# First attention: the maxima turned one step earlier, the first group's rows loaded eight at a time, and the last batch's projections placed between the first maxima

### Which function is being tuned?

```python
def _L0_attn_ref(x, w_qkv, w_proj, b_proj):
    B, N, C = x.shape                      # 4, 1024, 128
    H, D = 16, C // 16
    scale = D ** (-0.5)
    qkv = grouped_linear(x, w_qkv, None).reshape(B, N, 3, H, D)
    qkv = jnp.transpose(qkv, (2, 0, 3, 1, 4))
    q, k, v = (qkv[0] * scale, qkv[1], qkv[2])
    attn = jnp.einsum('bhnd,bhmd->bhnm', q, k)
    attn = jax.nn.softmax(attn, axis=-1)
    out = jnp.einsum('bhnm,bhmd->bhnd', attn, v)
    out = jnp.transpose(out, (0, 2, 1, 3)).reshape(B, N, C)
    return grouped_linear(out, w_proj, b_proj)
```

### What was edited?

Three things are changed. The turn of a half's maxima is issued behind step 4 or 12 instead of behind step 5 or 13. The first group's stack is loaded by the function that loads the others, 18 loads of eight partitions and four heads each, in place of 24 loads of one head each, and its first maximum waits for all of them. The projections of the last batch (four query and key halves, then the values in two halves) are issued behind the first six maxima instead of ahead of them.

```diff
-    if rel == 0 and s == 5:
+    if rel == 0 and s == 4:
         uses += [("turn", 0, 1, 0)]
     if rel == 0 and s == 9:
         uses += [("out", 0, 0, 0)]
-    if rel == 0 and s == 13 and nxt:
+    if rel == 0 and s == 12 and nxt:
         uses += [("turn", 1, 0, 0)]
...
-            for h in range(HG):
-                rows = slice(h * D0, (h + 1) * D0)
-                for i in range(3):
-                    at = slice(3 * i * D0, 3 * (i + 1) * D0)
-                    sp.dma_start(qst[at, 0, h, :], parts_dram[0, i, rows, :].unsqueeze(0).broadcast_to([3, D0, N]))\
-                      .then_inc(head_loaded[min(h, 1)], 16)
-                    sp.dma_start(kst[at, 0, h, :], parts_dram[1, :, rows, :]).then_inc(head_loaded[min(h, 1)], 16)
-            for w in range(2):
-                store_parts(sp, 0, w, own, P)
-            sp.wait_ge(parts_stored[0], 64)
-            sp.wait_ge(rows_filled, 2)
-
             def load_stack(g, u):
...
+            load_stack(0, 0)
+            for w in range(2):
+                store_parts(sp, 0, w, own, P)
+            sp.wait_ge(parts_stored[0], 64)
+            sp.wait_ge(rows_filled, 2)
...
-            for b in range(B):
-                pe.wait_ge(xcm_loaded[min(b, 1)], 16)
-                for w, done in ((0, q_done), (1, k_done)):
...
+            def project(b, w, t):
+                bank = (6 - 2 * w) if b else 2 * w
+                if t == 0:
+                    if w == 0:
+                        pe.wait_ge(xcm_loaded[min(b, 1)], 16)
+                        wait(pe, v_evac, 2 * b if b > 1 else 0)
+                    elif b:
+                        pe.wait_ge(k_evac if b > 1 else v_evac, b - 1 if b > 1 else 2)
+                mm = pe.matmul(PS[:, bank + t, :], wq_bd[:, w * C:(w + 1) * C],
+                               xcm[:, b * N + 512 * t:b * N + 512 * t + 512], start=True, stop=True)
+                if t == 1:
+                    mm.then_inc(k_done if w else q_done, 1)
+
+            def project_values(b, half):
+                if half == 0:
+                    wait(pe, q_evac, b)
+                for t in range(4 * half, 4 * half + 4):
...
+                if half == 1:
+                    mm.then_inc(v_done, 1)
+            for b in range(B - 1):
+                for w in range(2):
+                    for t in range(2):
+                        project(b, w, t)
+                for half in range(2):
+                    project_values(b, half)
...
-                    if half == 0 and k % 4 == 0:
-                        if isinstance(it, int) and it == 0 and u == 0:
-                            pe.wait_ge(head_loaded[min(h, 1)], 18 * 16 if h else 6 * 16)
-                        elif k == 0:
-                            pe.wait_ge(stack_loaded[u], it * LOADS + (LOADS if u else 0))
+                    if half == 0 and k == 0:
+                        pe.wait_ge(stack_loaded[u], it * LOADS + LOADS)
...
             for k in range(16):
                 for i in range(2):
                     max_half(0, 0, 0, k, i, k, ring_bank(k, True))
+                if k < 4:
+                    project(B - 1, k // 2, k % 2)
+                elif k < 6:
+                    project_values(B - 1, k - 4)
```

More of the change, by code:

```diff
@@ L317, in network_kernel @@
         (upper_ready, lower_ready) = sems("upper_ready lower_ready")
-        head_loaded = [sem(f"head_loaded{i}") for i in range(2)]
         (rows_filled, vaug_ready) = sems("rows_filled vaug_ready")
@@ L1163, in _ @@
                                    start=True, stop=True)
-                mm.then_inc(v_done, 1)
+                if half == 1:
[6 more added lines that the diff above has]
+                    project_values(b, half)
             def max_half(it, u, half, k, i, used, bank):
```

### What does the profiler show before the change?

The page is one execution under the profiler, slowest core; times in us unless marked ns, Lnnn a source line. Parts: engine busy times, 40 slices in busy tenths (PEclk is TensorE's granted clock), DMA queues, the critical chain, the costliest instruction groups (busy, mean ns, idle before and its releaser), DMA issues.

```text
span 2263.6 us, 42649 instructions
## 1 busy us (share of the span) xinstructions
PE 1876.5 (83%) x13296; PEld 1013.3 (45%) x13296; DVE 1529.6 (68%) x2882; ACT 1260.6 (56%) x3168; POOL 887.8 (39%) x857
## 2 busy tenths in 40 slices
PE   7999898997999998708985775999988879898793
PEld 2222232232322322608873542666665546666562
DVE  4777676775767883424555657888875468888566
ACT  2566565665666676405554433777762357777431
POOL 3422000000000000574543325889871078899412
PEclk8899999998999999659997996999998889999897
DMA  3434333233234311312211011111110011111000
GB/s 101 91 93 90 49 55 52 43 51 47 46 47 68 49 25 35 115 53 60 59 57 52 19 56 43 29 31 29 28 25 0 0 24 29 28 28 28 15 0 38
DMA packets 103947, 101.19 MB, mean 45 GB/s; under 512 B 16568, under 2 KB 77112, under 8 KB 103288
## 3 DMA queue, kind: packets, MB, share of 16 engines
q1 hardware_dynamic: 99448, 90.36, 19.3%
q0 software_dynamic: 4352, 8.95, 1.1%
HBM read 43.10 MB, written 39.26 MB: 36 GB/s over the span
## 4 chain that ended last, share of the span: by engine, by line
PE 49%; POOL 14%; DVE 11%; issue 10%; ACT 7%; DMA 5%; SPq 1%; POOLq 0%; DVEq 0%; ACTq 0%
PE PS L1203 9%; PE PS L1216 9%; PE PS L1177 8%; POOL rqk L832 4%; POOL qkr L838 3%; PE PS L1336 3%; PE PS L1515 3%; POOL xbuf L773 3%; DVE mneg L1552 3%; DMA qst<-max_dram 2%; PE PS L1344 2%; ACT pbuf L1075 2%; PE PS L1523 2%; DMA max_dram<-mT 2%; POOL qkr L844 2%
## 5 line engine op out<-in xcount | busy, mean ns | idle before, releaser
L1552 DVE TENSOR_REDUCE mneg<-PS 128x1 f32<-128x1024 f32 x512 | 603.9, 1220 | 217.5 <-PE PS L1177 217.4
L893 ACT ACTIVATE probs<-PS 128x512 f32<-128x512 f32 x1024 | 534.0, 602 | 295.6 <-PE PS L1203 275.4
L1203 PE MATMUL PS<-qst,kst 75*128 75x512 bf16 x1024 | 398.3, 394 | 53.4 <-DMA qst<-max_dram 25.5
L1177 PE MATMUL PS<-kst,qst 72*128 72x512 bf16 x1024 | 402.5, 398 | 14.2 <-DVE mneg L1552 9.8
L704 POOL CAST mparts<-mneg 128x16 bf16<-128x16 f32 x32 | 6.3, 196 | 747.4 <-DVE mneg L1552 747.4
L1216 PE MATMUL PS<-probs,vaug 128*32 128x512 f32 x2048 | 281.8, 623 | 0.1
L1203 PEld LDWEIGHTS PS<-qst,kst 75*128 75x128 bf16 x1024 | 101.9, 100 | 324.2 <-ACT probs L893 163.0
L1075 ACT ACTIVATE pbuf<-PS,nb 128x128 f32<-128x128 f32 x512 | 183.4, 388 | 67.6 <-DVE nb L1859 67.6
L832 POOL TENSOR_TENSOR rqk<-rin,neghalf 128x16 f32<-128x16 f32 x64 | 208.9, 3264 | 5.3
L1427 PE MATMUL PS<-wl,hs 128*128 128x512 f32 x384 | 187.7, 625 | 8.4 <-DVE prod L1847 4.2
L1177 PEld LDWEIGHTS PS<-kst,qst 72*128 72x128 bf16 x1024 | 100.6, 100 | 137.2 <-DVE mneg L1552 38.1
(11 more groups left out here) (243 smaller groups left out, 3289.5 us busy)
## 6 DMA issues: line engine op xcount, KB each, us to landing
xbuf<-zeros SPq DMA_DIRECT2D x32, 645.0 KB, 8.0
veven<-vodd SPq DMA_DIRECT2D x129, 128.0 KB, 2.3
qst<-parts_dram SPq DMA_DIRECT2D x135, 64.0 KB
kst<-parts_dram SPq DMA_DIRECT2D x135, 64.0 KB
xt<-xbuf SPq DMA_DIRECT2D x72, 64.5 KB
parts_dram<-parts SPq DMA_DIRECT2D x6, 768.0 KB, 4.3
wpk<-in_moe_w SPq DMA_DIRECT2D x16, 256.0 KB, 4.8
yg<-ybuf SPq DMA_DIRECT2D x16, 256.0 KB, 3.1
```

Source lines behind the costliest of these rows:

```text
L893: act.activation(probs[:, s % 2, h, :], PS[:, score_bank(u, s, h), :], ACT.Exp).then_inc(exp_done, 1)
L1177: mm = pe.matmul(PS[:, bank + i, :], qst[0:TERMS, u, h, qt * P:(qt + 1) * P], kst[0:TERMS, u, h, i * 512:i * 512 + 512], start=True, stop= ...
L1203: pe.matmul(PS[:, score_bank(u, s, h), :], kst[0:SROWS, u, h, kt * P:(kt + 1) * P], qst[0:SROWS, u, h, 512 * half:512 * half + 512], start ...
L1552: dve.tensor_reduce(mneg[:, half, k:k + 1], PS[:, bank:bank + 2, :].rearrange("p a b -> p (a b)"), AX.X, ALU.max, negate=True).then_inc(ri ...
```

### How fast was the old version?

| | us |
|---|---|
| median of three runs | 2266.44 (2266.26 to 2272.83) |
| profiled execution, its time | 2265.42 |
| its span | 2263.6 |
| TensorE busy | 1876.5 (83%) |
| VectorE busy | 1529.6 (68%) |
| ScalarE busy | 1260.6 (56%) |
| mean granted TensorE clock | 0.913 of full |
| row maxima, line 1552, each | 1.22 |
| score matmuls, line 1203, idle before, ended by the load of the maxima | 25.5 |

### Faster or slower?

Faster: a run takes 1.0% less time than it did.

| | before | after |
|---|---|---|
| median | 2266.8 us (2266.26 to 2272.83, 4 runs) | 2244.98 us (2242.18 to 2246.08, 4 runs) |
| span of the profiled execution | 2263.6 us | 2240.3 us |
| first addition behind the attention (VectorE, x_tm) | 904.96 us | 882.32 us |

The ratio is 0.9896 with a 95% interval of 0.9877 to 0.9915. Of the 23.3 us by which the span is shorter, 22.6 us are gained before the attention ends.

A forecast was written before the change was run, and what follows sets the result against it. The prediction took TensorE to bound the attention stage, 75 to 900 us. From 2266.4 us it took 24 us for the turn and 6 us for the start, giving 2236 us, range 2227 to 2250.

The forecast's parts named there:

- The turn: Attention half groups: turning the maxima one step sooner removes nearly all TensorE waits for reloaded maxima, a gain of 24 us.
- The start: Before the first turn: regrouped loads and moved projections bring it to about 51 us instead of 57.66, a 6 us gain.
- the first group's eighteen loads: At the kernel's start: eighteen loads issue in 6 us, so everything has landed at about 30 us.
- the forecast's own slots: First group's maxima: six slots of about 1.4 us and ten of 1.2 us put the first turn at about 51 us.
- The rival: First group's loads, a follow-up's theory: the store beside them delays them; held back, first maximum at 29 to 31 us.
- The projections: Last batch, at the start: 5.6 us of projections leave the path ahead of the maxima and come between them.

### Why the prediction held in sum and failed at the start

**The main cause.** The kernel is faster because the maxima are turned one step sooner. With that alone the ratio is 0.9914 (0.988 to 0.9947), against 0.9896 (0.9877 to 0.9915) for the whole change; with the new start alone it is 1.0005 (0.998 to 1.0029). Before, TensorE waited 25.5 us in 31 waits for maxima that came back through DRAM, 0.5 to 0.95 us in 29 of them; now it waits 0.4 us in all. The trace of the kernel with the turn alone shows 0.7 us. Since TensorE had no slack elsewhere, each wait that went made its half group shorter: 0.77 us on average in 26 of them, 20.0 us together.

**The turn was forecast at 24 us, and the mechanism was right.** By the trace it brought more: from the first turned maxima to the end of the attention the changed kernel is 28.7 us faster, and the kernel with the turn alone 25.9 us. GpSimd has split the maxima 0.9 us before TensorE wants them (89.47 against 90.39), and the reload has about 2 us of slack. The forecast added waits alone. Two things on top of them worked against each other, and a third, behind the first turned maxima, is told further down:

- Two waits of before took the clock with them. One of 2.73 us at 649 us was followed by a granted clock of 0.50, and its half group took 31.29 us instead of the usual 24.65, so 6.6 us in all. The windows of the kernel before (columns: stretch, its length, busy time and count of TensorE, weight loads, VectorE, ScalarE and GpSimd, granted clock, busy share of the DMA engines, GB/s):

```profile
650.00:656.00 6.00, 4.11 (x16) 1.23 (x16) 2.12 (x2) 2.39 (x4) 0.00 (x0) 0.70 0.23 43
656.00:662.00 6.00, 6.00 (x24) 1.24 (x16) 2.78 (x3) 2.78 (x5) 0.00 (x0) 0.50 0.55 68
662.00:668.00 6.00, 6.00 (x36) 2.18 (x36) 4.09 (x6) 3.90 (x8) 0.00 (x0) 0.95 0.54 69
```

The changed kernel holds the full clock in the same stretch:

```profile
650.00:656.00 6.00, 6.00 (x40) 2.17 (x36) 4.83 (x6) 4.19 (x9) 0.00 (x0) 1.00 0.54 69
656.00:662.00 6.00, 6.00 (x40) 1.72 (x32) 5.02 (x6) 4.44 (x9) 1.23 (x5) 1.00 0.54 71
```

A second wait, 1.35 us at 874 us, also stood before a stretch at the low clock (0.50 from 881 to 885 us). The stretches around the two account for 7.28 and 5.35 us of the gain. The kernel with the new start alone, which turns as late as before, repeats both in its trace: a wait of 2.32 us at 170 us is followed by clocks of 0.71 and 0.72 and a half group of 27.91 us, and one of 1.36 us at 873 us by 0.55. How often an execution meets a wait over 2 us isn't known: each of the two traces with the late turn has one, at different places. The Trainium skill, "TensorE: Matmul & The Clock Gate", section "HAM oscillation — how this bites in real kernels", describes the same pattern, waits for a transfer that bring the clock down for the work behind them, in a kernel that waits for each of its tiles. The trace agrees on the pattern, with one wait of 2.73 us and 6.6 us lost.

- The three half groups in which the instruction loop turns became 6.5 us longer, 4.7 of them in the first. There ScalarE stands still with nothing to wait for in the profile, and TensorE's clock falls. The ScalarE row of before, then of after:

```profile
234.10 2.06 ACT L893 ACTIVATE probs<-PS 128x512 f32<-128x512 f32 x4 [8.69 <-issue]
```

```profile
236.16 2.06 ACT L886 ACTIVATE probs<-PS 128x512 f32<-128x512 f32 x4 [11.58 <-issue]
```

That this follows from the earlier turn isn't shown. With the late turn the three took 111.5 us in sum (before) and 112.3 us (new start alone). With the early turn they took 111.0 us (the second store held back), 111.2 us (the projections back in front), 117.0 us (the first heads loaded two at a time), 118.0 and 118.1 us (the whole change, twice) and 120.8 us (the turn alone). What makes them longer stays open.

**The start was forecast at 6 us of gain, and this step failed.** The prediction let the first group's eighteen loads land at about 30 us, because they are issued in 6 us. They landed at 39.3 us, and the first turn came 6.05 us later instead of 6 us sooner (the forecast's own slots gave 51 us against 57.66, so 6.7, taken as 6). Issue wasn't their limit. The windows of the changed kernel, where the loads are alone in the queue (columns as above):

```profile
32.00:34.00 2.00, 0.00 (x0) 0.00 (x0) 0.00 (x0) 0.00 (x0) 0.00 (x0) 0.50 0.53 65
34.00:36.00 2.00, 0.00 (x0) 0.00 (x0) 0.00 (x0) 0.00 (x0) 0.00 (x0) 0.50 0.54 66
```

At 65 GB/s 1.18 MB take 18 us. The kernel before already showed it for the second group's stack, which has the same form and size. In its windows:

```profile
44.00:50.00 6.00, 5.24 (x11) 0.66 (x10) 5.94 (x6) 0.00 (x0) 0.00 (x0) 0.50 0.47 69
50.00:60.00 10.00, 8.07 (x18) 1.37 (x17) 8.94 (x10) 0.00 (x0) 3.14 (x6) 0.50 0.54 68
```

So fewer issues brought the last row only from 40.9 to 39.3 us, while the first maximum, which used to need one head, now needs all four and moved from 33.5 to 39.3 us. The row of the kernel before:

```profile
33.53 1.03 PE L1177 MATMUL PS<-kst,qst 72*128 72x512 bf16 x4
```

The rival, that the 1.18 MB store beside the loads held them up, fell: with the store held back until they had landed the first maximum still started at 38.7 us, 19.9 us behind the first issue as with the store beside them. With the stack loaded two heads at a time, and the first maximum waiting for the first two alone, it started at 30.4 us. The half share of the engines fits a rule of the Trainium skill, "DMA: Bandwidth & Descriptors", section "Why a DMA increments its semaphore by 16 and not by 1": a transfer uses the largest number of engines, up to sixteen, that divides the slowest dimension of both its sides. Both sides have eight rows here, so that is eight of sixteen. The trace agrees, with a busy share of 0.53 to 0.54.

**The projections were said to leave the path ahead of the maxima.** They left a path that had become idle. TensorE stood still for 12.05 us before the first maximum, more than the 5.6 us that they need, and between the maxima they cost: from the first maximum to the first copy of turned maxima the kernel took 25.1 us with them there and 22.2 us with them in front, so 2.9 us. The forecast of the slots (1.4 us each at the full clock) missed that the clock had fallen in the idle time: the first two took 2.6 us each.

**What the start cost, and the low clock behind it.** The copies meant here are VectorE's copies of the turned maxima, one per half group. Against the kernel before, the 6.05 us lost at the first copy are 3.45 us at the second. That isn't the start's doing, as the earlier turn alone shows the same: its first copy comes 0.41 us later than before and its second, the one step taken out, 2.48 us sooner. What gives these 2.6 to 2.9 us back is the clock. A window of the kernel before, then the same of the kernel with the turn alone (columns as above):

```profile
74.00:78.00 4.00, 4.00 (x15) 0.70 (x13) 2.45 (x2) 1.79 (x3) 0.00 (x0) 0.50 0.55 78
```

```profile
74.00:78.00 4.00, 4.00 (x25) 1.28 (x27) 3.35 (x3) 3.22 (x8) 0.00 (x0) 1.00 0.54 73
```

With the late turn the full clock comes back 20.3 us behind the first copy (at 78.9 us before, and 20.5 us behind it with the new start alone). With the early turn it comes back 14.2 to 14.9 us behind it, in the turn alone (73.1 us), the whole change (79.5 us) and the kernels with the projections in front and the store held back. Only with the stack loaded two heads at a time, where TensorE waited 1.87 us for the first reload, did it take 27 us, and there most of the 11.8 us won at the first copy went again. Why the clock comes back sooner with the early turn stays open.

Set against the turn alone, the new start costs 5.6 us at the first copy, 5.9 us at the second and 5.8 us at the 13th. From the 20th on it is 2.84 us, as the second half group with a loop turn took 41.2 us with the turn alone and 38.2 us with the whole change. The times don't show this cost: both kernels lie within each other's interval.

**The size.** The forecast was 30 us less; the medians differ by 21.8 us in the first comparison and by 29.0 us (2266.66 to 2237.7) when both were run again. The range held both. By the trace, up to the end of the attention, it is 22.6 us for the 30 that were forecast. The start is off by about 12 us (+6.05 for -6). The turn brought 28.7 us for 24, as the clock, at the two long waits and behind the first copy, gave more than the loops took back (6.5 us). No term of the sum stood for the clock or for the loops, so that the sum came so near is in part luck.

### What carries over to other kernels?

A short wait that repeats on the engine that bounds a stage is worth its sum, and a long one more where the granted clock is low behind it: look for both before counting. When loads are regrouped into fewer issues, take the time to landing from the rate of the same form elsewhere in the trace, and keep the first consumer waiting for its own part only. Work moved out of a path is worth moving only if the engine isn't idle there afterwards.

### What did the runs show of the hardware that was not expected?

- The loads of eight rows (four heads each) kept 0.54 of sixteen DMA engines busy (8.6 engines) and moved 64 GB/s, so 7.4 GB/s for each busy engine. The former loads of one head moved 68 GB/s with a share of 0.19 (3.0 engines), 22 GB/s each. Why a busy engine moves three times less in the new form wasn't tried and stays open.
- Where the loops turn, ScalarE or TensorE stood still for 8.6 to 12.7 us in the different kernels, and the clock fell each time. The half groups there took from 33.7 to 41.3 us instead of 23.7 to 24.9, which is as much as the effects of the start that were looked for.
- A small store of turned maxima (24 KB) landed in 1.4 us in the median and in 6.8 us with a stack's loads ahead of it in the queue.
- TensorE's clock came back 14.2 to 14.9 us behind the first turned copy with the early turn and 20.3 to 20.5 us with the late one, although TensorE was busy throughout from 66 us on both in the kernel before (back at 78.9 us) and with the turn alone (73.1 us).
